# Edge weights of the layer 1 sums: applied by ACT to the gathered rows instead of by VectorE in the selections

**Profile.** One profiled execution on the slowest core, in us unless ns is written; L12 is line 12 of the kernel. 1 busy time (PEld: TensorE's weight loads), 2 busy tenths in 40 slices (PEclk: granted clock), 3 DMA queues, 4 the chain that ended last, 5 costly groups with the idle time before them and its releaser, 6 DMA issues. The chain is left out here.

```text
span 4212.9 us, 62699 instructions
## 1 busy us (share of the span) xinstructions
PE 3256.3 (77%) x10704; PEld 1864.7 (44%) x10705; DVE 2837.2 (67%) x7711; ACT 1502.9 (36%) x4135; POOL 2687.4 (64%) x2872
## 2 busy tenths in 40 slices
PE   3699997677777777647777777776978888888787
PEld 2464443344444444334454454444644444443343
DVE  9666554666666666668878878888955555555555
ACT  3533332222222222257777777776610000000000
POOL 0441215777777777677777777774047777777776
PEclk9999997878788878766767766777987777767776
DMA  2334443333333333344444444443133333333333
GB/s 78 104 105 163 168 159 122 111 112 110 111 112 110 111 112 110 97 131 138 134 135 138 132 138 138 132 137 83 40 92 111 111 110 111 111 110 111 111 110 98
DMA packets 201757, 490.36 MB, mean 116 GB/s; under 512 B 53712, under 2 KB 93382, under 8 KB 201598
## 3 DMA queue, kind: packets, MB, share of 16 engines
q0 software_dynamic: 133568, 366.25, 31.1%
q1 hardware_dynamic: 68030, 122.52, 8.2%
HBM read 407.91 MB, written 86.00 MB: 117 GB/s over the span
## 5 line engine op out<-in xcount | busy, mean ns | idle before, releaser
L1773 DVE TENSOR_TENSOR b_sums<-b_sums,a_ps 128x256 f32 x1764 | 741.6, 420 | 564.4 <-PE a_ps L1780 543.6
L1739 POOL DMA_INDIRECT Hh<-rel_t,a_r_idx x882 | 839.3, 952 | 324.5 <-issue 237.3
L1739 POOL DMA_INDIRECT a_G<-m_t,a_r_idx x882 | 835.6, 947 | 303.4 <-issue 247.9
L1339 POOL DMA_INDIRECT Hh<-z_t,at_r_idx x882 | 836.6, 949 | 271.5 <-issue 256.9
L1780 PE MATMUL a_ps<-a_G,a_S 128*128 128x256 f32 x1764 | 813.0, 568 | 206.8 <-issue 75.5
L1780 PE MATMUL a_ps<-Hh,a_S 128*128 128x256 f32 x1764 | 703.8, 500 | 298.1 <-issue 114.7
L1653 PE MATMUL at_ps<-Hh,at_S 128*128 128x260 f32 x1764 | 771.6, 564 | 168.6 <-DVE b_sums L1483 110.7
L1780 PEld LDWEIGHTS a_ps<-a_G,a_S 128*128 128x128 f32 x1764 | 379.6, 260 | 609.3 <-DVE a_S L1765 285.9
L1780 PEld LDWEIGHTS a_ps<-Hh,a_S 128*128 128x128 f32 x1764 | 341.4, 231 | 609.2 <-issue 249.9
L1653 PEld LDWEIGHTS at_ps<-Hh,at_S 128*128 128x128 f32 x1764 | 368.4, 257 | 326.2 <-DVE Hh L1473 108.2
L1483 DVE TENSOR_TENSOR b_sums<-b_sums,at_ps 128x260 f32 x882 | 373.7, 424 | 117.7 <-DVE b_sums L1483 46.0
(11 more groups left out here) (382 smaller groups left out, 3809.0 us busy)
## 6 DMA issues: line engine op xcount, KB each, us to landing
rel_t<-t_o SPq DMA_DIRECT2D x98, 512.0 KB, 2.6
at_drow<-item_ldst_d SPq DMA_DIRECT2D x49, 576.0 KB
Hh<-rel_t,a_r_idx POOLq DMA_INDIRECT x882, 2.8
Hh<-z_t,at_r_idx POOLq DMA_INDIRECT x882
a_G<-m_t,a_r_idx POOLq DMA_INDIRECT x882, 2.8
z_t<-a_o SPq DMA_DIRECT2D x49, 132.0 KB, 2.0
h_d<-Hh SPq DMA_DIRECT2D x5, 1280.0 KB, 5.5
m_t<-t_o SPq DMA_DIRECT2D x49, 128.0 KB, 1.7
```

The source lines that it names most:

```text
L1339: pool.indirect_dma_start(out=G[:, b, k, :], out_offset=None, in_=env["z_t"][:, :], in_offset=bass.IndirectOffsetOnAxis(ap=r_idx[:, b, k:k ...
L1739: pool.indirect_dma_start(out=self.G[:, k, :], out_offset=None, in_=self.table[:, :], in_offset=bass.IndirectOffsetOnAxis(ap=self.r_idx[:, ...
L1773: v.tensor_tensor(to, to, self.ps[k % NS][:, :], ALU.add).then_inc(self.added, 1)
```

**Old kernel.**

- median of 3 runs: 4212.04 us
- the profiled execution: its own time, its span: 4214.7 us, 4212.9 us
- granted TensorE clock, share of full speed, mean: 0.785
- busy over the span: PE, DVE, POOL, ACT: 77%, 67%, 64%, 36%
- layer 1 sums: first gather, last gather: 666.3 us, 1773.0 us

**Reference program.**

```python
h = jnp.maximum(_layernorm(x), 0.0)
seg = dst * 8 + edge_type
sums = segment_sum(h[src], seg, 6250 * 8).reshape(6250, 8, 256)
mean = sums / jnp.maximum(counts, 1.0)
conv = jnp.einsum('nrh,rho->no', mean, W_rel) + h @ W_root + bias
x = x + layernorm(gelu(conv) + h) * gamma + beta
```

**Modification.** VectorE's selection is 1 or 0, without the weight. ACT waits for the gather of an item, multiplies each of its 128 rows by the edge's weight in place (Copy with a scale per partition), and signals `weighed`, on which TensorE waits instead of on the gather. ACT's other work of a turn is cut in more pieces and laid between the 18 weighings. Layer 3 sums, which use the same class without weights, stay as they were.

```diff
     def select(self, v, i, k, c):
         wait(v, self.products, i - NS + 1)
-        if self.weighted:
-            v.tensor_scalar(self.S[:, k % NS, :], self.env["iota"][:, :], self.r_dst[:, c:c + 1],
-                            self.r_wgt[:, c:c + 1], ALU.is_equal, ALU.mult).then_inc(self.built, 1)
-        else:
-            v.tensor_scalar(self.S[:, k % NS, :], self.env["iota"][:, :], self.r_dst[:, c:c + 1], None,
-                            ALU.is_equal).then_inc(self.built, 1)
+        v.tensor_scalar(self.S[:, k % NS, :], self.env["iota"][:, :], self.r_dst[:, c:c + 1], None,
+                        ALU.is_equal).then_inc(self.built, 1)
+
+    def weigh(self, act, g, k, n):
+        c = n * U + k
+        act.wait_ge(self.gs[k], 16 * (g + 1))
+        act.activation(self.G[:, k, :], self.G[:, k, :], ACT.Copy, scale=self.r_wgt[:, c:c + 1]).then_inc(self.weighed, 1)
...
     def product(self, pe, g, k):
         i = U * g + k
         pe.wait_ge(self.built, i + 1)
-        pe.wait_ge(self.gs[k], 16 * (g + 1))
+        if self.weighted:
+            pe.wait_ge(self.weighed, i + 1)
+        else:
+            pe.wait_ge(self.gs[k], 16 * (g + 1))
...
                 def step(g, n, later=None):
+                    late = not (isinstance(g, int) and g == 0)
+                    def weigh(a, b):
+                        for k in range(a, b):
+                            m.weigh(act, g, k, n)
                     t = m.turn_tiles(mybir.EngineType.Activation, g)
+                    weigh(0, 2)
                     if later is not None:
                         z_rows(g - 2, (n - 2) % NB, t[0], later)
+                    weigh(2, 3)
                     m.stage(act, g + 2, (n + 2) % NB)
+                    weigh(3, 4)
                     root_rows(g, n, t[2])
-                    late = not (isinstance(g, int) and g == 0)
+                    weigh(4, 8)
+                    root_copy(g)
+                    weigh(8, 10)
                     if late:
                         gelu_rows(g - 1)
-                    root_copy(g)
+                    weigh(10, 13)
                     if late:
-                        deviations(g - 1)
-                        next_rows(g - 1, t[1])
+                        variance_root(g - 1)
+                    weigh(13, 16)
+                    if late:
+                        next_root(g - 1)
+                        next_norm(g - 1, t[1])
+                    weigh(16, U)
+                    if late:
+                        next_copy(g - 1)
```

More of the change, by code:

```diff
@@ L1717, in __init__ @@
         self.gs = [ph.sem(f"gathered{k}") for k in range(U)]
+        self.weighed = ph.sem("weighed")
     def groups(self, engine, step):
@@ L1851, in gelu_rows, with variance_root, next_root, next_norm @@
                     act.activation(gl[:, :], cv[:, :], ACT.Gelu).then_inc(gelu, 1)
-                def deviations(g):
+                def variance_root(g):
                     act.wait_ge(var1, g + 1)
                     act.activation(mv1[:, 3:4], mv1[:, 1:2], ACT.Sqrt, bias=env["eps_c"][:, 0:1]).then_inc(root1, 1)
+                def next_root(g):
                     act.wait_ge(var2, g + 1)
                     act.activation(mv2[:, 4:5], mv2[:, 1:2], ACT.Sqrt, bias=env["eps_c"][:, 0:1]).then_inc(root2, 1)
-                def next_rows(g, t):
+                def next_norm(g, t):
                     act.wait_ge(updated, g + 1)
@@ L1863, in next_rows, with next_copy @@
                         .then_inc(normed2, 1)
+                def next_copy(g):
                     act.wait_ge(turned2, g + 1)
@@ L1903, in _ @@
                 gelu_rows(RT - 1)
-                deviations(RT - 1)
-                next_rows(RT - 1, t[1])
+                variance_root(RT - 1)
+                next_root(RT - 1)
+                next_norm(RT - 1, t[1])
+                next_copy(RT - 1)
                 z_rows(RT - 1, (RT - 1) % NB, t[1], (RT - 1) // NB)
```

**After the run.** The edit hardly moved the run time (+0.13%).

| | before | after |
|---|---|---|
| median of 20 runs | 4214.39 us (4211.11 to 4218.28) | 4219.63 us (4216.38 to 4221.25) |
| the profiled execution's span | 4212.9 us | 4218.6 us |
| granted TensorE clock, mean | 0.785 | 0.779 |
| busy over the span: PE, DVE, POOL, ACT | 77%, 67%, 64%, 36% | 76%, 67%, 64%, 45% |
| layer 1 sums, first to last gather | 1106.7 us | 1108.0 us |

The ratio is 1.0013, with an interval of 1.0007 to 1.0019: 5.2 us (0.13%) longer, clear of the noise but less than 0.2%. ACT does 882 operations more and nearly nothing of it is seen in the time.

What follows compares the result with a forecast made beforehand. GpSimd's gathers, one every 1.25 us or 22.5 us a turn of 18, were taken to bound the layer 1 sums and hide ACT's added work. Only the drain counted: 4212.0 + 1.5 = 4213.5 us, between 4208 and 4236.

Steps and rivals of the forecast that it cites:

- The gathers pace the stage: Layer 1 sums: GpSimd starts a gather every 1.25 us, 882 in about 1,100 us, and never really waits for a slot.
- products 3 to 5 us later: Layer 1 sums: weighing, then the stalls around root, scales and norm, puts products some 3 to 5 us later.
- run 12 items ahead: Layer 1 sums: a gather may be 12 items, 15 us, ahead of the products; not a follow-up run.
- ACT's queue fits into the turn: Layer 1 sums: ACT's 15.3 us of work plus waits make about 20 us a turn, below the gathers' 22.5.
- perhaps 3 us: ACT's queue, each turn: waits other than the 1.9 us for VectorE before the second norm add perhaps 3 us.
- The lighter selection is off the path: VectorE's selection in layer 1 sums loses its second operand, 359 against 293 ns on the mean, without setting the time.
- The drain of about 1.5 us: After the last gather of layer 1 sums: one weighing of 0.5 us and a little queueing, about 1.5 us in sum.
- The total: Whole kernel: 4213.5 us, between 4208 and 4236, with chance 0.76 of staying within 0.2%.
- what is left is the drain: End of layer 1 sums: only the work after the last gather adds time, about 1.5 us on 4212.0 us.
- The way to be slower: Layer 1 sums: ACT's weighings and in-order waits set a 24.1 us turn, about 4290 us; chance of slower 0.19.

Runs made afterwards that it cites:

- ACT's half alone: The changed kernel with the weights put back into VectorE's selections, so each weight acts twice: 4217.91 us, ratio 1.0009 to the kernel before.

**Why the prediction was right.**

**The gathers pace the stage: right, and the main cause of the outcome.** With the gathers left out, the unchanged kernel's turn of 18 items fell from 22.6 to 19.3 us and the changed kernel's from 22.7 to 20.8 us. Both lie under the 22.5 us that 18 gathers take at one every 1.25 us, so the 1.5 us a turn that the change costs the other engines (73.9 us over the stage, 4128.94 against 4055.01 us) is hidden while GpSimd gathers. From first to last gather the stage took 1106.7 us before and 1108.0 us after, and GpSimd stood idle 0.3 us at most before a gather in both. I had also expected products 3 to 5 us later without harm, since a gather may run 12 items ahead of them. In the last turn they were 2.7 us later, and in all GpSimd's waits for a product did not grow (29.9 us before, 21.3 us after).

**ACT's queue fits into the turn: right.** I took 0.5 us for a weighing (504 ns measured) and 15.3 us of work a turn; it was 14.1. The difference is overlap: two weighings that follow on each other took 0.91 us in the timeline, not 1.01, and on the mean of a stretch of 200 us a weighing added 0.43 us of busy time (69.2 us for 160). ACT's wait of 1.9 us for VectorE before the second norm stayed to the tenth, the "perhaps 3 us" of other waits were 2.8. That adds up to 18.8 us of 22.5; most of the rest, 3.3 us, ACT waited for rows. The Trainium skill ("ScalarE: Activation LUTs", section "What ACT_TABLE_LOAD costs") gives an activation with one operand per partition 280 ns + 0.833 ns per element, an estimate of 493 ns for the 256 elements here, and back-to-back activations an overlap of about 93 ns. The trace agrees within 3% on the first (504 ns) and closely on the second (0.10 us).

**The lighter selection is off the path: right.** It fell from 359 to 296 ns (299.4 us for 835 to 246.6 us for 832), and with this half alone (selections without weights, nobody weighing) the kernel took 4216.39 us beside 4214.21, no change beyond the interval.

**The drain of about 1.5 us (one weighing of 0.5 us and a little queueing behind the last gather): right in kind, too small.** From the start of the last gather to the next stage it was 22.4 us before and 24.4 us after, 2.0 us more. In single profiles each, the two kernels without weighing on ACT had 22.4 and 21.9 us there, the four with it 24.1 to 25.1 us. The last rows of the last turn now pass through ACT, where the norm of the tile before stands in the same queue: ACT waited 1.90 us for VectorE, did that norm, and only then weighed the last two items. Putting that norm ahead of the last weighings did not help (25.1 us), since then the weighings wait for it.

**The total: in the range, but the step "what is left is the drain" falls short.** Predicted was 1.5 us more; measured 5.2 us (0.13%, 0.07 to 0.19%), and the drain is 2.0 us of it. The 3 us beyond it have no cause shown. The two profiles, 5.7 us apart in span, say where they lie: 0.4 us ahead of the first gather of this stage, 1.3 us between its first and last gather, and 2.1 us in the layer 3 sums (1103.1 us before, 1105.2 us after from first to last gather), whose work the change leaves as it was. There GpSimd's idle time was 303.4 us in both and its gathers took 837.8 us instead of 835.6; in the layer 1 stage the gathers took 840.5 us instead of 839.3, with 0.2 us more idle. So nearly all of the excess is no wait that the weighing brings but slightly longer gathers, on the mean 1 to 3 ns each. Nor does it follow the weighing: over the six kernels with gathers the layer 1 stretch ranged from 1103.9 to 1108.0 us, and the shortest is that with the weighings cut in halves, which does the most work on ACT and took 4214.78 us in one run. ACT's half alone cost 3.7 us. Why the gathers of the changed kernel took longer stays open.

**The way to be slower** (ACT's work and waits make its turn 24.1 us, longer than the gathers' 22.5, and the time 4290 us) did not come. It was further off than I thought: with 2.9 us more of ACT's work a turn (each weighing in two halves) the time was still that of before, as most of the work went into ACT's waits for gathers, which fell from 156.2 to 45.9 us.

**What to carry to other kernels.**

Where one engine issues at a fixed beat without ever waiting, work can be moved among the others as long as each in-order queue still ends its turn within the beat; price it as busy time plus waits for other engines, and look at the engine's wait for the paced data: that is what is left. To learn what such a move costs once the beat is gone, take the beat away in both versions: here 5.2 us became 74 us, and whoever speeds up the gathers later will meet it. Don't add further work to the turn found in this way: by that sum 2.9 us more a turn should have shown here, and it did not. What does show at once is the end of the stage, where the last data pass through a longer chain.

**What the runs showed of the hardware.**

An operation of 128 columns with a scale per partition took 393 ns on the mean and one of 256 took 504 ns, but two halves in a row took 0.69 us. So cutting a weighing in two cost 0.19 us (by the busy time of whole turns 0.16 us, 2.9 us over 18), where the sum of the durations says 0.28 us; busy time, not the sum of durations, is the measure for an engine whose operations overlap.
